# A fused attention block in float32: keys' transposes behind the next pair's latent, turned Q next to turned probabilities, and new orders of all engines' lists

## What was changed

No instruction is added or removed; each engine's list is put in a new order. In the Q stage TensorE makes the key transposes of a pair's second sequence inside the next pair, behind `latent(p, 0)`, `latent(p, 1)` and the first of A11_B11's four steps; those of the first sequence move from S2_T2 into S3_T3. The loads of x run about one to one and a half pairs less far ahead. In the attention stage `q_transposes` stand beside `prob_transposes` in four places of a step instead of two, and the output products of a pair come earlier. The other engines' lists in attention, and all lists of the start, of the first two pairs and of the passage between the stages, are in a new order too and are not shown.

```diff
@@ SyncE, Q stage @@
             def pair_step(p):
-                last, ahead, far, farther, farthest = p.moved(-1), p.moved(1), p.moved(2), p.moved(3), p.moved(4)
+                last, ahead, far = p.moved(-1), p.moved(1), p.moved(2)
+                load_x(far.seq(0))
+                load_xt(ahead.seq(0), 1)
                 store_unit(last, 3)
-                load_x(farther.seq(1))
                 store_kv(last.seq(1))
                 store_q(last, 2)
-                store_q(last, 3)
-                load_stat(ahead.seq(1))
                 load_chunk(p)
                 store_unit(p, 0)
                 load_xt(ahead.seq(1), 0)
-                load_stat(far.seq(0))
+                load_stat(ahead.seq(1))
+                store_q(last, 3)
+                load_x(far.seq(1))
                 load_xt(ahead.seq(1), 1)
                 store_q(p, 0)
-                load_x(farthest.seq(0))
                 store_unit(p, 1)
+                store_q(p, 1)
                 store_kv(p.seq(0))
+                load_stat(far.seq(0))
+                store_unit(p, 2)
                 load_xt(far.seq(0), 0)
-                store_q(p, 1)
-                store_unit(p, 2)
-                load_xt(far.seq(0), 1)
...
@@ GpSimd, Q stage @@
             def pair_step(p):
                 ahead, far = p.moved(1), p.moved(2)
                 h_low(p.seq(1), 1)
                 make_sum(p, 0)
+                pick(ahead.seq(1))
                 make_sum(p, 1)
                 make_sum(p, 2)
                 make_sum(p, 3)
...
                 normalize(ahead.seq(0), 0)
                 normalize(ahead.seq(0), 1)
                 unit_sum(p, 1)
+                h_low(ahead.seq(0), 0)
                 unit_sum(p, 2)
                 unit_sum(p, 3)
-                pick(ahead.seq(1))
-                pick(far.seq(0))
-                h_low(ahead.seq(0), 0)
                 normalize(ahead.seq(1), 0)
                 normalize(ahead.seq(1), 1)
                 h_low(ahead.seq(0), 1)
                 h_low(ahead.seq(1), 0)
+                pick(far.seq(0))
...
@@ TensorE, Q stage @@
             def pair_step(p):
+                last = p.moved(-1)
                 latent(p, 0)
                 latent(p, 1)
-                q_part(p, A11_B11, range(HALF))
+                q_part(p, A11_B11, [0])
+                k_transposes(last.seq(1))
+                q_part(p, A11_B11, range(1, 4))
                 q_part(p, A12_B21, range(HALF))
-                q_part(p, S1_T1, range(0, 2))
+                q_part(p, S1_T1, range(HALF))
+                q_part(p, S2_T2, range(0, 2))
                 kv(p.seq(0))
-                q_part(p, S1_T1, range(2, 4))
-                q_part(p, S2_T2, range(0, 2))
-                k_transposes(p.seq(0))
                 q_part(p, S2_T2, range(2, 4))
                 q_part(p, S4_B22, range(HALF))
-                q_part(p, S3_T3, range(HALF))
+                q_part(p, S3_T3, range(0, 2))
+                k_transposes(p.seq(0))
+                q_part(p, S3_T3, range(2, 4))
                 kv(p.seq(1))
                 q_part(p, A22_T4, range(HALF))
-                k_transposes(p.seq(1))
...
@@ ScalarE, Q stage @@
             def pair_step(p):
-                last, ahead, far, farther = p.moved(-1), p.moved(1), p.moved(2), p.moved(3)
-                kt_high(last.seq(1))
-                deviation(far.seq(1))
+                last, ahead, far = p.moved(-1), p.moved(1), p.moved(2)
+                h_high(p.seq(1), 1)
+                v_high(last.seq(1))
                 unit_high(last, 3)
                 s_high(p, 0)
+                deviation(ahead.seq(1))
+                kt_high(last.seq(1))
                 s_high(p, 1)
                 ckvt_high(p)
                 s_high(p, 2)
                 snapshot(p, 0)
                 unit_high(p, 0)
                 modulate(ahead.seq(0), 0)
-                v_high(p.seq(0))
+                s_high(p, 3)
                 h_high(ahead.seq(0), 0)
                 modulate(ahead.seq(0), 1)
                 snapshot(p, 1)
                 unit_high(p, 1)
+                snapshot(p, 2)
+                v_high(p.seq(0))
+                h_high(ahead.seq(0), 1)
+                deviation(far.seq(0))
                 kt_high(p.seq(0))
-                h_high(ahead.seq(0), 1)
-                s_high(p, 3)
-                snapshot(p, 2)
-                deviation(farther.seq(0))
                 modulate(ahead.seq(1), 0)
+                unit_high(p, 2)
                 h_high(ahead.seq(1), 0)
-                unit_high(p, 2)
-                v_high(p.seq(1))
                 modulate(ahead.seq(1), 1)
-                h_high(ahead.seq(1), 1)
...
@@ VectorE, Q stage @@
             def pair_step(p):
-                last, farther = p.moved(-1), p.moved(3)
+                last, ahead, far = p.moved(-1), p.moved(1), p.moved(2)
+                statistics(ahead.seq(1), 1)
+                aggregate(ahead.seq(1))
                 q_add(last, 2)
-                statistics(farther.seq(0), 0)
+                q_multiply(last, 3)
+                k_multiply(last.seq(1))
+                k_add(last.seq(1))
+                unit_low(last, 3)
                 v_low(last.seq(1))
-                statistics(farther.seq(0), 1)
-                q_multiply(last, 3)
-                unit_low(last, 3)
-                kt_low(last.seq(1))
                 q_add(last, 3)
                 s_low(p, 0)
+                statistics(far.seq(0), 0)
+                kt_low(last.seq(1))
                 s_low(p, 1)
+                statistics(far.seq(0), 1)
+                unit_low(p, 0)
+                s_low(p, 2)
+                add_snapshot(p, 0)
                 ckvt_low(p)
-                s_low(p, 2)
-                unit_low(p, 0)
-                add_snapshot(p, 0)
-                aggregate(farther.seq(0))
-                statistics(farther.seq(1), 0)
                 q_multiply(p, 0)
+                aggregate(far.seq(0))
+                q_add(p, 0)
+                s_low(p, 3)
+                unit_low(p, 1)
                 k_multiply(p.seq(0))
+                v_low(p.seq(0))
                 k_add(p.seq(0))
-                statistics(farther.seq(1), 1)
-                q_add(p, 0)
-                v_low(p.seq(0))
-                unit_low(p, 1)
-                kt_low(p.seq(0))
-                s_low(p, 3)
                 add_snapshot(p, 1)
                 q_multiply(p, 1)
                 q_add(p, 1)
                 add_snapshot(p, 2)
+                kt_low(p.seq(0))
                 unit_low(p, 2)
-                k_multiply(p.seq(1))
-                aggregate(farther.seq(1))
-                k_add(p.seq(1))
+                statistics(far.seq(1), 0)
                 q_multiply(p, 2)
...
@@ TensorE, attention stage @@
             def attention_step(p):
                 before, last, ahead = p.moved(-2), p.moved(-1), p.moved(1)
                 scores(p.seq(0), 0)
-                weighted_values(last.seq(0), 3)
-                o_part(before, S2_T2, [3])
-                o_part(before, S4_B22, [0])
+                o_part(before, S4_B22, [3])
+                o_part(before, S3_T3, [0])
                 prob_transposes(last.seq(1), 1)
-                o_part(before, S4_B22, range(1, 4))
+                weighted_values(last.seq(1), 0)
+                o_part(before, S3_T3, range(1, 4))
                 scores(p.seq(0), 1)
-                weighted_values(last.seq(1), 0)
+                weighted_values(last.seq(1), 1)
                 prob_transposes(last.seq(1), 2)
-                o_part(before, S3_T3, [0])
                 scores(p.seq(0), 2)
-                o_part(before, S3_T3, [1])
-                weighted_values(last.seq(1), 1)
-                o_part(before, S3_T3, [2])
+                o_part(before, A22_T4, range(HALF))
+                weighted_values(last.seq(1), 2)
                 prob_transposes(last.seq(1), 3)
-                o_part(before, S3_T3, [3])
+                q_transposes(p.seq(1), 0)
+                o_part(last, A11_B11, range(0, 2))
                 scores(p.seq(0), 3)
-                q_transposes(p.seq(1), 0)
-                weighted_values(last.seq(1), 2)
-                o_part(before, A22_T4, range(HALF))
                 weighted_values(last.seq(1), 3)
+                prob_transposes(p.seq(0), 0)
                 q_transposes(p.seq(1), 1)
-                prob_transposes(p.seq(0), 0)
+                o_part(last, A11_B11, range(2, 4))
                 scores(p.seq(1), 0)
-                o_part(last, A11_B11, range(0, 3))
                 prob_transposes(p.seq(0), 1)
-                o_part(last, A11_B11, [3])
                 o_part(last, A12_B21, [0])
                 weighted_values(p.seq(0), 0)
+                o_part(last, A12_B21, [1])
                 scores(p.seq(1), 1)
-                o_part(last, A12_B21, range(1, 4))
+                o_part(last, A12_B21, [2])
+                prob_transposes(p.seq(0), 2)
```

(161 more changed lines are left out.)

497 lines of the change are left out of this document (224 added, 273 removed).

## What the kernel has to compute

```python
proj = t_emb @ W_ada.T + b_ada
scale, shift = proj[:, :C], proj[:, C:]
h = (x - mu) * rsqrt(var + 1e-5)                  # per token
h = h * (1.0 + scale[:, None, :]) + shift[:, None, :]
q = heads(h @ Wq.T)                               # 16 heads
c_kv = h @ Wkd.T                                  # latent of 256
k, v = heads(c_kv @ Wku.T), heads(c_kv @ Wvu.T)   # 4 heads
q, k = rope(q), rope(k)
attn = softmax(q @ k.T / 8, with the mask)        # mask is all open for T = 128
y = attn @ v
out = x + y @ Wo.T
```

## Where the time went without the edit

| | |
|---|---|
| time, median of 3 runs | 1119.75 us |
| the profiled execution: its time | 1117.24 us |
| its span | 1115.4 us |
| TensorE busy | 1040.4 us (93%) |
| VectorE busy | 812.0 us (73%) |
| ScalarE busy | 765.9 us (69%) |
| GpSimd busy | 754.9 us (68%) |
| TensorE in 0 to 100 us (start) | busy 65.68 us |
| TensorE in 100 to 500 us (Q stage) | busy 372.66 us |
| TensorE in 700 to 1000 us (attention) | busy 300.00 us |
| TensorE, 1080 to 1115.4 us | busy 29.01 of 35.40 us |

### Its profile

The page is one execution under the profiler, slowest core; times in us unless marked ns, Lnnn a source line. Parts: engine busy times, 40 slices in busy tenths (PEclk is TensorE's granted clock), DMA queues, the critical chain, the costliest instruction groups (busy, mean ns, idle before and its releaser), DMA issues.

```text
span 1115.4 us, 20446 instructions
## 1 busy us (share of the span) xinstructions
PE 1040.4 (93%) x5664; PEld 867.7 (78%) x5664; DVE 812.0 (73%) x1374; ACT 765.9 (69%) x2266; POOL 754.9 (68%) x632
## 2 busy tenths in 40 slices
PE   4598999989998989999989999999999999999997
PEld 2277877778787777788768888888888888888876
DVE  2788988787888777787697666776666766666762
ACT  3676766666666556665498877778778778777771
POOL 0598878677877677797246766566765567665664
PEclk9789999999999999999999999999999999999999
DMA  9948766567665665655996434423434335344321
GB/s 339 334 118 211 236 197 201 168 190 226 207 197 165 201 169 170 199 186 193 321 388 275 171 133 171 139 99 139 161 140 169 98 110 169 133 168 151 124 85 57
DMA packets 86084, 203.86 MB, mean 183 GB/s; under 512 B 12816, under 2 KB 31376, under 8 KB 83600
## 3 DMA queue, kind: packets, MB, share of 16 engines
q1 hardware_dynamic: 80704, 203.06, 54.7%
q10 hardware_dynamic: 5328, 0.17, 0.3%
HBM read 129.77 MB, written 73.43 MB: 182 GB/s over the span
## 4 chain that ended last, share of the span: by engine, by line
PE 64%; DMA 15%; DVE 7%; ACT 5%; issue 4%; POOL 3%; SPq 2%; DVEq 0%; ACTq 0%; POOLq 0%
PE bank L937 51%; DMA kv_dram<-kvout 8%; PE bank L929 7%; PE bank L1096 3%; PE bank L1097 3%; DMA ada1b<-w_ada_t 2%; DMA cut_raw<-wo_t 2%; DMA stat_dram<-mv 1%; POOL xt L677 1%; ACT probs L1505 1%; ACT h L1360 1%; DVE bank L1837 1%; DMA xin<-x_in 1%; DVE kvout L1783 1%; DVE cut_out L1783 1%
## 5 line engine op out<-in xcount | busy, mean ns | idle before, releaser
L937 PE MATMUL bank<-w_hi,a_hi 128*128 128x512 f32 x896 | 360.8, 403 | 17.0 <-POOL a_lo L677 13.1
L937 PE MATMUL bank<-w_hi,a_lo 128*128 128x512 f32 x896 | 352.1, 393 | 0.0
L937 PE MATMUL bank<-w_lo,a_hi 128*128 128x512 f32 x896 | 351.5, 392 | 0.0
L937 PEld LDWEIGHTS bank<-w_hi,a_hi 128*128 128x128 f32 x896 | 169.0, 189 | 56.2 <-POOL a_lo L677 14.7
L677 POOL TENSOR_TENSOR xt<-xt,stat 128x512 f32<-128x512 f32 x124 | 187.2, 1518 | 33.6 <-DMA xt<-x_t 28.8
L937 PEld LDWEIGHTS bank<-w_hi,a_lo 128*128 128x128 f32 x896 | 168.6, 188 | 37.1
L677 POOL TENSOR_TENSOR probs<-probs,rsum 128x512 f32<-128x512 f32 x128 | 132.6, 1041 | 95.5 <-DVE rsum L1947 95.3
L937 PEld LDWEIGHTS bank<-w_lo,a_hi 128*128 128x128 f32 x896 | 169.2, 189 | 30.2
L1505 ACT ACTIVATE probs<-bank,negmax 128x128 f32<-128x128 f32 x512 | 180.9, 373 | 8.0 <-DVE negmax L1941 7.4
L677 POOL TENSOR_TENSOR a_lo<-y,a_hi 128x512 fp32r<-128x512 f32 x96 | 123.9, 1291 | 84.4 <-ACT a_hi L1327 84.4
L1965 DVE TENSOR_TENSOR y<-bank,y_corr 64x512 f32<-64x512 f32 x128 | 86.8, 678 | 65.4 <-ACT y_corr L1327 64.7
(11 more groups left out here) (101 smaller groups left out, 2095.9 us busy)
## 6 DMA issues: line engine op xcount, KB each, us to landing
kv_dram<-kvout SPq DMA_DIRECT2D x32, 768.0 KB, 6.4
xin<-x_in SPq DMA_DIRECT2D x32, 512.0 KB, 5.3
q_dram<-q_out SPq DMA_DIRECT2D x64, 256.0 KB, 5.5
q_in<-q_dram SPq DMA_DIRECT2D x32, 512.0 KB, 5.1
kt_in<-kv_dram SPq DMA_DIRECT2D x32, 512.0 KB, 3.6
x_res<-x_in SPq DMA_DIRECT2D x16, 1024.0 KB, 7.4
out<-x_res SPq DMA_DIRECT2D x32, 512.0 KB, 6.3
xt<-x_t SPq DMA_DIRECT2D x62, 256.0 KB, 3.4
```

The lines of the kernel that those rows point to most:

```text
L937: last = pe.matmul(acc, a, w, start=(not adds and first and m == 0), stop=(final and m == 2), skip_group_check=adds)
```

## A guess before measuring

TensorE was taken as the limit, idle in the Q stage through waits for k_rope. The sum was 1119.75 - 26.2 (waits) - 8 (clock) + 6 (costs) = 1091.6 us, predicted as 1092 us, range 1080 to 1108 us.

## On the chip

The kernel now needs 2.9% less time.

The kernel after takes 1089.04 us, the median of 4 runs, beside 1121.9 us for the kernel before, the median of 4: the ratio is 0.9707, with an interval of 0.9681 to 0.9734. The profiled executions have spans of 1088.1 and 1115.4 us, 27.3 us apart.

What follows compares the result with a forecast made beforehand.

Steps and rivals of the forecast that it cites:

- The limit is TensorE, and its idle time in the Q stage is the wait for k_rope.: Q stage: TensorE limits, busy 92.17 of 100 us; idle time nearly all key transposes waiting for k_rope, 26.2 us in 12 waits.
- The change moves the second sequence's transposes behind the next pair's latent; the keys have more time, and all of the 26.2 us go.: Q stage, pair ends: keys get several microseconds more to be ready, so all 26.2 us of TensorE's waits go.
- The lower clock behind the waits costs another 8 us.: Whole Q stage: TensorE's granted clock of 0.95 costs up to 5 us in 100; estimated saving 8 us.
- 6 us come back: less slack on VectorE and GpSimd, x one pair later, the kvout store close to its next use.: VectorE and GpSimd slack, later x fetches, and the kvout buffer stored close to its next use: 6 us set against the gain.
- The start may go either way; I count zero.: Start and passage between the stages: the new order may be worth a few microseconds either way; counted as zero.
- Turned Q next to turned probabilities saves nothing.: Attention: no saving from adjacent transposes; steps are 0.44 us between groups, 0.35 us out, 0.32 us for the matmul behind.
- The strongest way to the other side: the later key work holds up the next pair's split, some 3 us in each of 14 pairs.: Q stage rival: later v_high, k_multiply, kvout store and x delay the split, cancelling the gain: 1126 us; slower by over 0.5%: 0.04.

## Looking back

### Why the prediction was right, and which step of it was not

**The main cause.** The kernel became faster, 0.9707 of the time before, because the whole key work of both sequences of a pair (the keys' matmuls, ScalarE's copy of the values into kvout, the rope of the keys, the transposes, the split and the store) comes later in the lists, so that ScalarE's wait for the store of the one kvout buffer, which is stored before it is filled again, no longer stands right ahead of work that TensorE needs at once. With that moved alone, and every other order as before, the kernel took 0.9667 of the time of before (0.9616 to 0.9718), and TensorE's waits between 100 and 500 us fell from 27.2 to 3.5 us. ScalarE's waits for the store fell too, from 38.1 to 24.5 us, and the store landed after a median of 5.0 in place of 6.4 us; what of the gain is the sooner landing, and what the slack behind the wait, is not separated.

**"The limit is TensorE, and its idle time in the Q stage is the wait for k_rope."** Right. The wait for k_rope, the keys' rope on VectorE, went from 26.2 to 3.1 us, and the 15 pairs between the first and the last latent took 428.1 in place of 457.6 us.

**"The change moves the second sequence's transposes behind the next pair's latent; the keys have more time, and all of the 26.2 us go."** The amount was nearly right (23.1 us went), the reason was not; this is the step that failed. With these transposes moved alone, and their split and store behind them, the wait for k_rope did fall to 1.1 us, but the time stayed, ratio 0.9974 (0.9947 to 1.0001): TensorE waited 21.9 us for the split of the next pair's h (a_lo) instead. I had stopped at the engine that the wait names. One link further back ScalarE waited 38.1 us for the store before it could touch kvout, and the high part of the next pair's h stood behind that in its list. Moving the values' copy and the rope of the second sequence as well still gave nothing clear of noise, 0.9977 (0.9950 to 1.0005); in its trace the first sequence of the next pair runs into the second's store. With all lists old and just the store made as two transfers, values first, the kernel took 0.9830 of the time of before (0.9802 to 0.9858). The place of the transposes is necessary all the same: put back alone in the kernel after, they cost 49.9 us of waits between 100 and 500 us, and the kernel took 1.0468 of the time of before. So the change works through both the later place and the store, and the forecast had the store on the side of the costs.

ScalarE works its list strictly in order, and this is what carried the wait from one consumer to the other. The Trainium skill says so in "PSUM — Partial Sum Buffer", section "Engine vs sequencer instructions": the queues of ScalarE, VectorE and GpSimd are strict FIFO. The trace agrees: before, the copy of the next pair's h ran at 340.34 us, behind the copy of the values that had waited until 338.31 us.

**"The lower clock behind the waits costs another 8 us."** About right, though not separated. The granted clock between 100 and 500 us rose from 0.97 to 1.00, and in the kernel with the transposes put back, with still more waits, it was 0.94. The stretch from the first to the last latent got 29.5 us shorter although 15 more matmuls start in it, some 3.4 us at 0.23 us each, so by this estimate some 33 us for the same work. TensorE's idle time in it went from 31.0 us (457.6 less 426.6 busy) to 7.9 us (428.1 less 420.2), 23.0 us less. Some 10 us are left, of which the clock is the likeliest part.

**"6 us come back: less slack on VectorE and GpSimd, x one pair later, the kvout store close to its next use."** 5.8 us came back, some 6.5 us for the same work, but not from there; that the size agrees is luck. In the Q stage TensorE has 4.7 us of waits in all, and the kvout store, which I had put down as a cost of the change, is where its gain lies. The 5.8 us are behind the last latent, in the passage between the stages, attention and the end, whose orders changed too: all five kernels with the old orders there take 583.8 to 584.4 us from the last latent's split to the end, all three with the new ones 589.3 to 590.2 us. 2.7 of the 5.8 us lie in the passage and the other 3.1 us in the last 166 matmuls, which take 45.8 in place of 42.7 us, at a granted clock of 0.96 in place of 1.00. Which of the orders costs it was not tried. TensorE's named waits behind the last latent are 12.3 us after and 9.5 before; but with the key work alone moved they are 12.1 us as well, and that kernel needs 584.3 us there, so the waits alone do not explain it.

**"The start may go either way; I count zero."** Right. The first latent's split comes 3.6 us earlier (70.4 in place of 74.0 us), but 12 matmuls fewer start ahead of it, some 2.8 us; in the first 100 us both kernels do 372 matmuls.

**"Turned Q next to turned probabilities saves nothing."** Right for the steady part of attention. In the timeline of after, a pair of transposes and the matmuls behind it:

```profile
961.87 0.60 PE L927 MATMUL bank<-ident,probs 128*128 128x128 f32 x4
962.30 0.60 PE L927 MATMUL bank<-ident,q_in 128*128 128x128 f32 x4
962.66 0.48 PE L935 MATMUL bank<-w_hi,a_hi 128*128 128x512 f32 x1
962.97 0.39 PE L935 MATMUL bank<-w_lo,a_hi 128*128 128x512 f32 x1
```

The steps are 0.43, 0.36 and 0.31 us, as before the change, where they were 0.44, 0.35 and 0.32 us. Over 420 us of attention, with TensorE busy all the time, the rows of before and then of after:

```profile
631.60:1051.60 420.00, 420.00 (x2425) 357.44 (x2424) 286.69 (x534) 330.38 (x1131) 270.10 (x233) 1.00 0.41 141
```

```profile
598.50:1018.50 420.00, 420.00 (x2423) 358.69 (x2422) 288.80 (x532) 329.54 (x1121) 274.17 (x235) 1.00 0.40 139
```

2425 and 2423 matmuls in the same time: no difference that this can show.

**"The strongest way to the other side: the later key work holds up the next pair's split, some 3 us in each of 14 pairs."** Not in the kernel after, where the waits for a_lo are 1.6 us between 100 and 500 us. But it is what the move of the transposes does without the rest: moved alone, they brought 10 such waits of up to 3.1 us. The price put on it does not add up either: 14 times 3 us on top of 1091.6 us is 1133.6 us, not 1126 us.

### What to carry to other kernels

A wait in the profile names the last link only. Before moving its consumer, ask what the producer waited for, and what else stands behind that wait in the producer's list: the freed consumer will meet it there, as here, where 26.2 us of waits for k_rope became 21.9 us of waits for a_lo. Where one buffer is filled, stored and filled again twice in a period, its uses have to be moved together and kept apart by the landing of the store; a wait that stays, 24.5 us on ScalarE here, costs little if what is behind it has slack. A store whose first part is needed back first can be made as two transfers with two semaphores, which gave over half of the gain (1.7 of 2.9%) with no list in a new order.

### What the runs showed of the hardware that was not expected

The same store of 768 KB took very different times to land, and in other orders other times. Worked out from issue and landing of the 32 stores in each trace, it was 3.2 to 10.5 us before (median 6.4), 3.7 to 6.9 us with the key work alone moved (median 5.0), and 3.3 to 9.1 us after (median 4.1). Before, the store issued at 328.52 us let ScalarE go on at 338.31 us, 9.8 us later, while the core's DMA engines were busy 0.93 and 0.91 of the time between 328 and 336 us. So a place in a list that suits the median is not safe. The Trainium skill, in "DMA: Bandwidth & Descriptors", section "Rules for kernel authors", advises to issue a DMA early and to wait for its semaphore late; the runs agree as far as they go: the kernel with only the key work moved took 0.9667 of the time, but it moved the store's issue as well as its waiters. The same section advises to merge many small transfers into a large one, and puts the bound below which overhead rules at 64 KB; the parts here, 256 and 512 KB, are above it, and in the kernel before, two of them were better than one of 768 KB (0.9830 of the time).

The kernel before took 1110.79 us (median of 19) beside one set of kernels and 1120.14 us (median of 7) beside another, 0.8% apart. The two sets ran on different chips. Differences of this size between sets say nothing of a kernel.
